# A prologue reordered: constants on another queue, projection weights first, and unread products in two waits

### Which function is being tuned?

```python
tokens = einsum('bpi,hi->bph', patches(X), W) + b        # 64 patches of 28x28x3 per image, 128 features
h = concat([class_token, tokens], axis=1) * pos_embed    # (128, 65, 128), float32
h = h + attention(layernorm(h))    # over the 128 images, for each of 65 tokens; gated block: a damped moving average (4 decays), relu projections,
                                   # softmax(q k' + relative bias), sigmoid mix, layernorm * ln_w + ln_b
h = h + experts(layernorm(h))      # 8 experts; each takes its top 1024 rows by a softmax over rows,
                                   # gelu(x W1 + b1) W2 + b2, weighted and added back
```

### What was edited?

Four things. The nine constant loads (decays, router weights, relative bias, value bias, layernorm weights) are issued from GpSimd's queue instead of ScalarE's. TensorE transposes the projection weights first and the small matrices second, with the order of ScalarE's evacuations turned accordingly. The passes of chunk 0 run ahead of the bias product and of the last nine weights' transposes, and wait for the six evacuations of the projection weights alone. Twelve products that nobody reads stand ahead of the wait for the finished constants, and ten behind chunk 1's passes in the class token's first stage (in addition to the unread products that the kernel had in its last slots).

```diff
@@ -508,6 +508,16 @@
                                pattern=[[-1, 128]], channel_multiplier=1)
             pool.affine_select(out=flip, in_=flip, compare_op=ALU.not_equal, fill=1.0, base=-127,
                                pattern=[[1, 128]], channel_multiplier=1).then_inc(const_ready.sem, 1)
+            for n, v in enumerate((damping, decay, ema_expansion)):
+                pool.dma_start(ema_in[:, n, :], v.rearrange("d h o -> d (h o)")).then_inc(c_loaded.sem, 16)
+            pool.dma_start(ema_in[:, 3, :], ema_proj).then_inc(c_loaded.sem, 16)
+            pool.dma_start(Wr[:, :], router_w).then_inc(c_loaded.sem, 16)
+
+            pool.dma_start(relN, bass.AP(rel_pos_w.tensor, MAXPOS - 128, [[1, 128], [1, 128]]))\
+                .then_inc(c_loaded.sem, 16)
+            pool.dma_start(nbv[:, :], bass.AP(proj_v_b.tensor, 0, [[0, 128], [1, V]])).then_inc(c_loaded.sem, 16)
+            pool.dma_start(lnw[:, :], bass.AP(ln_w.tensor, 0, [[0, 128], [1, D]])).then_inc(c_loaded.sem, 16)
+            pool.dma_start(lnb[:, :], bass.AP(ln_b.tensor, 0, [[0, 128], [1, D]])).then_inc(c_loaded.sem, 16)
 
             def rstd(done, per, mv, rs, gr):
 
@@ -677,17 +687,6 @@
             act.dma_start(WvN, proj_v_w.rearrange("(k p) d -> p k d", p=128)).then_inc(m_loaded.sem, 16)
             act.dma_start(WmN, proj_mx_w.rearrange("(k p) d -> p k d", p=128)).then_inc(m_loaded.sem, 16)
             act.dma_start(WhN, proj_h_w).then_inc(m_loaded.sem, 16)
-            for n, v in enumerate((damping, decay, ema_expansion)):
-                act.dma_start(ema_in[:, n, :], v.rearrange("d h o -> d (h o)")).then_inc(c_loaded.sem, 16)
-            act.dma_start(ema_in[:, 3, :], ema_proj).then_inc(c_loaded.sem, 16)
-            act.dma_start(Wr[:, :], router_w).then_inc(c_loaded.sem, 16)
-
-            act.dma_start(relN, bass.AP(rel_pos_w.tensor, MAXPOS - 128, [[1, 128], [1, 128]]))\
-                .then_inc(c_loaded.sem, 16)
-            act.dma_start(nbv[:, :], bass.AP(proj_v_b.tensor, 0, [[0, 128], [1, V]])).then_inc(c_loaded.sem, 16)
-            act.dma_start(lnw[:, :], bass.AP(ln_w.tensor, 0, [[0, 128], [1, D]])).then_inc(c_loaded.sem, 16)
-            act.dma_start(lnb[:, :], bass.AP(ln_b.tensor, 0, [[0, 128], [1, D]])).then_inc(c_loaded.sem, 16)
-
 
             def stage_C(n, piece):
 
@@ -716,18 +715,18 @@
 
             wt = WT[:, :, :].rearrange("p t k -> p (t k)")
             first_copy(0)
-            evacuate(0, VT[:, :], bank[5][:, 0:120])
-            evacuate(0, WvT[:, :], bank[5][:, 128:384])
-            evacuate(1, WmT[:, 0:4, :].rearrange("p k d -> p (k d)"), bank[6][:, :])
-            evacuate(2, WmT[:, 4, :], bank[7][:, 0:128])
-            evacuate(2, WhT[:, :, :].rearrange("p k d -> p (k d)"), bank[7][:, 128:384])
-            first_copy(1)
             for n in range(4):
-                evacuate(3 + n, wt[0:KROWS, 512 * n:512 * n + 512], bank[n][0:KROWS, :])
-            evacuate(7, wt[0:KROWS, 2048:2304], bank[4][0:KROWS, 0:256])
-            evacuate(7, wt[0:ROWS, 2304:2432], bank[4][0:ROWS, 256:384])
+                evacuate(n, wt[0:KROWS, 512 * n:512 * n + 512], bank[n][0:KROWS, :])
+            evacuate(4, wt[0:KROWS, 2048:2304], bank[4][0:KROWS, 0:256])
+            evacuate(4, wt[0:ROWS, 2304:2432], bank[4][0:ROWS, 256:384])
+            evacuate(5, VT[:, :], bank[5][:, 0:120])
+            evacuate(5, WvT[:, :], bank[5][:, 128:384])
+            evacuate(6, WmT[:, 0:4, :].rearrange("p k d -> p (k d)"), bank[6][:, :])
+            evacuate(7, WmT[:, 4, :], bank[7][:, 0:128])
+            evacuate(7, WhT[:, :, :].rearrange("p k d -> p (k d)"), bank[7][:, 128:384])
             act.wait_ge(*c_loaded.done(0))
             act.activation(ema_t[:, 0:2, :], ema_in[:, 0:2, :], ACT.Exp, scale=-1.0).then_inc(pro_sig.sem, 1)
+            first_copy(1)
             evacuate(8, relb[:, :], bank[7][:, 384:512])
             evacuate(9, G[0:ROWS, 0, :], bank[5][0:ROWS, :])
             evacuate(10, G[0:ROWS, 1, :], bank[6][0:ROWS, :])
@@ -934,7 +933,7 @@
             chain(dve.tensor_tensor(ema_c[:, :], ema_t[:, 3, :], ema_in[:, 3, :], ALU.mult))
             chain(dve.tensor_scalar(ema_c[:, :], ema_c[:, :], EMA_SCALE, None, ALU.mult))
             chain(dve.tensor_scalar(nbv[:, :], nbv[:, :], -1.0, None, ALU.mult))
-            dve.wait_ge(*pro_evac.done(0))
+            dve.wait_ge(*pro_evac.done(6))
             chain(dve.tensor_scalar(derived[:, 0:1], vcol(R_QKW), QSCALE, None, ALU.mult))
             chain(dve.tensor_scalar(derived[:, 1:2], vcol(R_QKB), QSCALE, None, ALU.mult))
             chain(dve.tensor_tensor(derived[:, 2:3], vcol(R_BMX + 4), vcol(R_BH), ALU.add))
@@ -1426,6 +1425,14 @@
         def _(pe):
 
             pe.wait_ge(*const_ready.done(0))
+            pe.wait_ge(*wp_ready.done(0))
+            for n in range(4):
+                for k in range(4):
+                    last = pe.transpose(bank[n][0:KROWS, 128 * k:128 * k + 128], WP[:, 4 * n + k, 0:KROWS], ident[:, :])
+                last.then_inc(pe_pro.sem, 1)
+            for k in range(2):
+                pe.transpose(bank[4][0:KROWS, 128 * k:128 * k + 128], WP[:, 16 + k, 0:KROWS], ident[:, :])
+            pe.transpose(bank[4][0:ROWS, 256:384], WP[:, 18, 0:ROWS], ident[:, :]).then_inc(pe_pro.sem, 1)
             pe.wait_ge(*v_loaded.done(0))
             pe.wait_ge(*m_loaded.done(0))
             pe.transpose(bank[5][:, 0:120], VN[0:120, :], ident[0:120, 0:120])
@@ -1439,27 +1446,6 @@
             for k in range(VC):
                 last = pe.transpose(bank[7][:, 128 + 128 * k:256 + 128 * k], WhN[:, 128 * k:128 * k + 128], ident[:, :])
             last.then_inc(pe_pro.sem, 1)
-            pe.wait_ge(*wp_ready.done(0))
-            for n in range(4):
-                for k in range(4):
-                    last = pe.transpose(bank[n][0:KROWS, 128 * k:128 * k + 128], WP[:, 4 * n + k, 0:KROWS], ident[:, :])
-                last.then_inc(pe_pro.sem, 1)
-            for k in range(2):
-                pe.transpose(bank[4][0:KROWS, 128 * k:128 * k + 128], WP[:, 16 + k, 0:KROWS], ident[:, :])
-            pe.transpose(bank[4][0:ROWS, 256:384], WP[:, 18, 0:ROWS], ident[:, :]).then_inc(pe_pro.sem, 1)
-            pe.wait_ge(*c_loaded.done(0))
-            pe.wait_ge(*pro_evac.done(4))
-            pe.matmul(bank[7][:, 384:512], flip, relN, start=True, stop=True).then_inc(pe_pro.sem, 1)
-            pe.wait_ge(*pro_evac.done(2))
-            pe.wait_ge(*wq_ready.done(0))
-            for h, (b, j0, j1, c0) in enumerate(((5, 0, 4, 0), (6, 4, 8, 0), (2, 8, 9, 0))):
-                if b == 2:
-                    pe.wait_ge(*pro_evac.done(7))
-                for j in range(j0, j1):
-                    last = pe.transpose(bank[b][0:ROWS, c0 + 128 * (j - j0):c0 + 128 * (j - j0) + 128], WQ[:, j, 0:ROWS], ident[:, :])
-                last.then_inc(pe_pro.sem, 1)
-            pe.wait_ge(*pro_evac.done(11))
-            pe.wait_ge(*consts_done.done(0))
 
             STREAM = [(n, t) for n in range(CHUNKS * NP) for t in range(passes_of(n))]
 
@@ -1499,21 +1485,38 @@
             UNREAD = {"T": 12, "P": 3, "V": 8, "L": 18, "I": 4}
             UNREAD_LAST = {"P": 3, "H": 8, "L": 16}
 
+            def unread(n):
+
+                for _ in range(n):
+                    pe.matmul(TOK[1][:, 0:128], WT[0:KROWS, 0, :], ident[0:KROWS, :], start=True, stop=True)
+
             def tokens_after(s, i, a, u):
                 if i == NP:
-                    for _ in range((UNREAD if a else UNREAD_LAST).get(s, 0)):
-                        pe.matmul(TOK[1][:, 0:128], WT[0:KROWS, 0, :], ident[0:KROWS, :], start=True, stop=True)
+                    unread((UNREAD if a else UNREAD_LAST).get(s, 0))
                     return
                 end = passes_till(CHUNKS * i + 4 * u + (4 if i or u else 6))
                 if a is CLS and s in FILL_CLS:
                     tokens_until(end, passes_till(FILL_CLS[s]))
+                    if s == "T":
+                        unread(10)
                 elif s == "end":
                     tokens_until(end, end)
                 elif a is not CLS:
                     tokens_until(FILL.get(s, 0), end)
 
+            pe.wait_ge(*pro_evac.done(5))
             tokens_until(PASSES, PASSES)
+            pe.wait_ge(*c_loaded.done(0))
+            pe.wait_ge(*pro_evac.done(10))
+            pe.matmul(bank[7][:, 384:512], flip, relN, start=True, stop=True).then_inc(pe_pro.sem, 1)
+            pe.wait_ge(*wq_ready.done(0))
+            for b, j0, j1 in ((5, 0, 4), (6, 4, 8), (2, 8, 9)):
+                for j in range(j0, j1):
+                    last = pe.transpose(bank[b][0:ROWS, 128 * (j - j0):128 * (j - j0) + 128], WQ[:, j, 0:ROWS], ident[:, :])
+                last.then_inc(pe_pro.sem, 1)
+            unread(12)
             pe.wait_ge(*pro_evac.done(14))
+            pe.wait_ge(*consts_done.done(0))
 
             def tile(t, gr, n):
                 return t[:, 128 * n:128 * n + 128]
```

### What did one profiled run look like?

The page is one execution under the profiler, slowest core; times in us unless marked ns, Lnnn a source line. Parts: engine busy times, 40 slices in busy tenths (PEclk is TensorE's granted clock), DMA queues, the critical chain, the costliest instruction groups (busy, mean ns, idle before and its releaser), DMA issues. The chain is left out here.

```text
span 914.6 us, 14196 instructions
## 1 busy us (share of the span) xinstructions
PE 774.9 (85%) x5055; PEld 610.8 (67%) x5055; DVE 550.2 (60%) x1248; ACT 446.3 (49%) x732; POOL 468.2 (51%) x477
## 2 busy tenths in 40 slices
PE   1699999999999999999999998785187998888680
PEld 1698888888888888888889886674134554444330
DVE  1212577887887787788797788666878431331110
ACT  2553767667667666666666752332540332222120
POOL 1313545555565455464565533511105778888875
PEclk9899999999999999999999999977557999899895
DMA  9988799988999999988998920000101244344432
GB/s 221 211 190 193 173 216 204 216 202 208 217 204 207 212 209 208 217 203 206 214 205 207 206 67 25 24 24 23 15 1 31 40 79 68 44 63 65 68 38 25
DMA packets 135057, 124.73 MB, mean 136 GB/s; under 512 B 17384, under 2 KB 125792, under 8 KB 134860
## 3 DMA queue, kind: packets, MB, share of 16 engines
q1 hardware_dynamic: 113600, 91.27, 43.9%
q0 software_dynamic: 18848, 31.58, 18.1%
q10 hardware_dynamic: 2540, 0.99, 0.5%
HBM read 87.99 MB, written 12.98 MB: 110 GB/s over the span
## 5 line engine op out<-in xcount | busy, mean ns | idle before, releaser
L1484 PEld LDWEIGHTS bank<-XS,WT 126*128 126x128 f32 (+1 forms) x2432 | 302.2, 190 | 24.7 <-issue 24.0
L1484 PE MATMUL bank<-XS,WT 126*128 126x128 f32 (+1 forms) x2432 | 307.6, 283 | 9.7 <-DVE stats L945 6.3
L703 ACT ACTIVATE XS<-XS 84x1152 f32<-84x1152 f32 (+1 forms) x192 | 185.0, 1034 | 0.3 <-DMA XS<-in_x 0.3
L594 POOL COPY XS<-XS 84x1152 f32<-84x1152 f32 x64 | 89.9, 1404 | 64.3 <-DMA XS<-in_x 32.3
L647 POOL DMA_INDIRECT out<-XS x64 | 103.8, 1623 | 26.8 <-issue 18.0
L637 POOL DMA_INDIRECT XS<-token_rows,XS x64 | 65.0, 1015 | 50.8 <-DVE XS L1357 31.6
L1007 DVE TENSOR_TENSOR_SCAN Y<-qdec,XT 128x512 f32<-128x512 f32 (+1 forms) x68 | 78.0, 1167 | 2.5 <-ACT XT L739 2.5
L887 ACT ACTIVATE XS<-bank,VT 128x512 f32<-128x512 f32 x64 | 44.0, 687 | 67.0 <-PE bank L1724 67.0
L607 POOL DMA_DIRECT2D XS<-XS x118 | 66.9, 569 | 17.3 <-POOL XS L594 17.3
L1724 PE MATMUL bank<-XS 128*128 128x512 f32 x128 | 68.8, 688 | 1.4 <-ACT XS L739 0.8
L1013 DVE SCALAR_TENSOR_TENSOR ET<-Y,ema_c,ET 128x512 f32<-128x512 f32 (+1 forms) x68 | 61.9, 911 | 1.8
(11 more groups left out here) (264 smaller groups left out, 1387.7 us busy)
## 6 DMA issues: line engine op xcount, KB each, us to landing
XS<-in_x SPq DMA_DIRECT2D x192, 392.0 KB
XS<-XS POOLq DMA_DIRECT2D x118, 189.0 KB, 7.3
out<-O SPq DMA_DIRECT2D x16, 256.0 KB, 9.6
token_rows<-XR SPq DMA_DIRECT2D x16, 256.0 KB, 9.1
XS<-in_L_ffn_W SPq DMA_DIRECT2D x16, 256.0 KB, 3.3
XS<-in_L_tok_W SPq DMA_DIRECT2D x1, 1176.0 KB, 9.2
XS<-token_rows,XS POOLq DMA_INDIRECT x65, 2.6
out<-XS POOLq DMA_INDIRECT x64, 3.3
```

Source lines behind the costliest of these rows:

```text
L594: pool.tensor_copy(ST[0:ROWS, n % 2, :, :, :].rearrange("p m j r -> p m r j"), px[:, :, :, PASSES:PATCH])\
L703: ins = act.activation(area(slice(0, ROWS), k // 4, piece, m0, m0 + CCOL // 2).rearrange("p m j r -> p m r j"), px[:, :, :, REST * piece:m ...
L1484: ins = pe.matmul(TOK[half][:, c0:c0 + CCOL], weights, pixels, start=(t == 0), stop=(t == passes_of(n) - 1))
```

### How long did it take before?

| | before |
|---|---|
| median of the runs | 916.71 us |
| profiled execution, its time | 916.55 us |
| its span in the profile | 914.6 us |
| TensorE matmul busy | 774.9 us (85%) |
| VectorE / ScalarE / GpSimd busy | 550.2 / 446.3 / 468.2 us |
| mean granted TensorE clock | 0.929 of full |

### What happened to the run time?

New time over old: 0.9964, so close to no change.

The changed kernel takes 914.34 us (median of 20 runs, 911.05 to 918.33) against 916.82 us for the kernel before in runs taken beside them (913.76 to 921.1). The medians are 2.5 us apart. The ratio is 0.9964, with a 95% interval of 0.9948 to 0.998: faster by 0.36%, some 3.3 us, with 1.8 to 4.8 us inside the interval. All ratios here leave out executions more than 1.5% above the fastest of their kernel: none of the changed kernel, but four, two and three of twelve, at 932 to 940 us, in the experiments with the constants left in ScalarE's queue, without the unread products and with the normalisation first. The profiled execution took 911.05 us, its span is 909.1 us; it lies at the fast end of its runs, so its span alone would say too much.

A forecast was written before the change was run, and what follows sets the result against it. TensorE was taken to bound the kernel (busy 98.47 of 100 us, 150 to 250 us). Of 7 us gained in the prologue, 4 to 4.5 would remain at chunk 2 and carry through: 912.3 us, range 908.8 to 915.0.

The forecast's parts named there:

- the class token's first transpose at about 33 us: Prologue on TensorE: after transposes, chunk 0's passes, bias, remaining weights and 12 unread products, 33 us instead of 40.27.
- the gain of 7 us is not kept: From chunk 1's shifted rows to chunk 2's start: waiting for the rows leaves 4 to 4.5 us of 7.
- the sum: Chunk 1's rows at about 33.6 us, passes 4.7, ten unread products 2.5: chunk 2 near 41 us, against 45.04.
- the constants leave ScalarE's queue, so it copies chunk 0 earlier: Prologue: nine constants off ScalarE's queue let it copy chunk 0 earlier; no separate size given.
- carried through the stream: After chunk 2's start: the remaining 4 to 4.5 us lead is kept through the TensorE-bound stream.
- The way to the other side: GpSimd's issues delay chunks 0 and 1's shifted rows, 22 unread products add: about 917.5 us; chance of slower 0.05.

### Why was the prediction right, and where its steps were off?

**The outcome.** Forecast were 912.3 us, 4.4 us under before, in a range of 908.8 to 915.0; measured were 914.34 us against 916.82, 2.5 us by the medians, and a ratio of 0.9964 (0.9948 to 0.998), some 3.3 us. The direction was right; the gain was put a third above what the ratio gives.

**The main cause is the new order together with its unread products.** With these alone, and the constants left in ScalarE's queue, the kernel is at 0.9957 (0.9938 to 0.9976), 3.9 us faster. With the constants moved alone it is at 1.0016 (0.9998 to 1.0034). Before, chunk 0's 19 passes stood behind the finished constants: TensorE waited 6.33 us, and the passes began at 34.18 us and took 6.26 at a lowered clock (0.66 from 30 to 40 us). Now the projection weights are transposed from 16.00 us on, while TensorE had stood idle until 20.37, and the passes begin at 24.02. What the order gives without the unread products isn't shown: with the order and the moved constants but none of the 22 products the kernel is at 0.9985 (0.9964 to 1.0006).

**The step "the class token's first transpose at about 33 us" came true, in part by luck.** It came at 32.92, by errors that cancel: the small matrices that TensorE needs first were there 1.5 us later than assumed (21.87 instead of 20.37), while the bias product and nine transposes took 1.2 us instead of 2, and the twelve unread products 2.7 instead of 3.

**The step "the gain of 7 us is not kept" was right, and it is where most of it goes.** The lead is 7.35 us at the class token's first transpose, 5.65 at chunk 1's first pass, 3.35 at chunk 2's. The first loss is mostly a wait of 1.53 us for chunk 1's shifted rows (pixel columns that GpSimd stages and moves by DMA). The second is the ten unread products, and under them the class token's operand (its normalised row), which stood behind chunk 3's pixels. These transfers kept their pace: the DMA engines are 0.97 to 0.99 busy from 20 to 40 us in both kernels, and in eight traces, whatever the order, chunk 3's copy on GpSimd starts no earlier than 36.94 us (37.06 before, 38.03 after). When the class token's normalisation and relu were moved ahead of the copies that wait for chunks 3 and 5, and the ten products left out, the second transpose came at 40.20 us, but chunk 2's passes then waited 1.25 us for their shifted rows and began at 41.73, against 41.69 in the changed kernel. In that execution chunk 1's pixels came 0.82 us later, so the near equality is chance; that transfers come next on the path is what it shows.

**One term of the sum was mis-sized, and one was missing.** Chunk 1's passes were put at 33.6 us and came at 34.73, because the shifted rows' issue began at 25.31 and not at 24.11: chunk 1's pixels were there later, at GpSimd's copy at 23.71 instead of 22.51. From there to chunk 2's first pass the sum had 7.2 us, and it was 6.96, so chunk 2's passes, put near 41 us, came at 41.69. A lead of 4 to 4.5 us was thus 3.35. What held the class token's operand until 40.75 us wasn't in the sum at all: its statistics wait on GpSimd behind chunk 3's copy. The ten unread products, priced at 2.5 us on the path, kept TensorE from that operand only from 40.75 to 41.58 us, some 0.8.

**The step "the constants leave ScalarE's queue, so it copies chunk 0 earlier" was true and without worth.** The copy started at 9.62 us instead of 16.32. With the order and the unread products but the constants left in place it stayed at 16.21, and the passes still began at 21.45. Chunk 0's load buffer was free earlier, but SyncE's queue began to issue chunk 3's load into it at 18.63 us instead of 19.20, as it was still issuing the loads of chunks 1 and 2 until 18.5. The move had a price instead: wherever the constants went through GpSimd's queue, TensorE's first small-matrix transpose was at 21.86 to 23.00 us and GpSimd's copy of chunk 1 at 23.59 to 24.53, and wherever they stayed with ScalarE, at 20.22 and 20.37, and at 22.30 and 22.51. The constants' transfers now run ahead of the matrices that are needed first: the largest of the constants took 8.0 us to land instead of 12.9, and the last of the matrices, issued 0.6 us later, 14.8 instead of 13.8. The Trainium skill, page "DMA: Bandwidth & Descriptors", section "Issuing engines are not separate DMA queues", says that transfers started by the scalar, sync and GpSimd engines run on the same 16 DMA engines and interleave; the traces agree, as the loads of ScalarE and SyncE came later when GpSimd issued the constants, with a DMA share of 0.97 to 0.99 from 20 to 34 us with either queue.

**The step "carried through the stream" held in one execution and not in another.** In the first trace the lead is 2.85 us at the transposes of the first group of token positions (83.29 against 86.14) and 3.27 at those of the last row of patches (511.34 against 514.61), and from 150 to 250 us TensorE is busy 98.47 of 100 us in both kernels. In a second execution of the same program TensorE waited 4.64 us for chunk 1's shifted rows instead of 1.53, and the passes then took 7.07 us instead of 4.78; the second transpose came at 45.92 us, later than the 44.93 of before, and the last row at 517.39. The lead was gone before the stream could carry it. Nor does the stream always carry a lead: without the unread products it was 2.72 us at the first group and nothing at the last row (514.71). The Trainium skill, page "TensorE: Matmul & The Clock Gate", "Part 1: The HAM clock gate", says that the array's clock runs at one of two rates, chosen by how busy the engine has been recently. The rows agree: in the traces with waits of 4.33 to 4.64 us the passes behind them took 7.01 to 7.42 us, at a granted clock of 0.50 to 0.52 from 35 to 40 us, which is the level of 1.2 GHz; behind waits of 1.17 and 1.53 us they took 4.78, and with the constants left in place, behind waits of 1.41 and 1.27 us close together, 6.27. The length of the wait doesn't settle it alone: before, chunk 0's passes took 6.26 us behind a wait of 6.33, and with only the constants moved 7.35 behind 5.36.

**The way to the other side was partly there.** That way was that the moved constants put off the shifted rows, the unread products come on top, and the early start is given back. The shifted rows did come later, by the 1.2 us of their issue, and the execution at 918.76 us shows that an early start can be given back; but it is one of nine, and their median is 913.07 us. What stays open is what decides the course of an execution, and whether the unread products pay: the interval without the 22 of them overlaps the changed kernel's.

### What carries over to other kernels?

Work moved into the prologue's idle time kept here only what was left at the next operands that a saturated DMA had to deliver, 3.35 of 10.16 us: follow the lead from step to step until it stops shrinking, separate what waits for a transfer from what TensorE's own work takes, and price the gain there, not at the first instruction. Moving small loads to a free queue freed the issuing engine, but their bytes went ahead of what was needed first, so check what they delay. And where a lead ends in a wait of several microseconds, count the passes behind it at the lower clock too, and read more than one trace before a number of one to three microseconds is believed.

### What did the runs show of the hardware that was not expected?

- An earlier arrival at a wait can be worse. When TensorE reached the wait for chunk 1's rows at 30 to 32 us with 4.3 to 4.6 us still to go, the 38 instructions behind it took 7.01 to 7.42 us; when it came later and waited 1.17 or 1.53 us, they took 4.78 (with the constants left in place, after waits of 1.41 and 1.27 us, 6.27). At the two ends that is 2.2 to 2.6 us on the path. In one of the long waits (4.60 us, without unread products) the rows came at 34.96, close to the 34.73 of the short one, so there the earlier arrival is what differs; in the two others the rows also came 1.3 and 2.0 us later.
- The landing of the same transfers differs between executions of one program: chunk 3's copy on GpSimd started at 38.03 us in one and at 40.72 us in the other, with 0.95 to 0.98 of the DMA engines busy around it in both.
- A lag can vanish: in the trace with only the constants' queue changed, the first group came 1.61 us later than before (87.75 against 86.14), and the last row at the same 514.61 us.
